# Weight and constant preparation of two attention stages done inside the MLP stages ahead of them, and one VectorE block cut in two

**Profiler page.** One profiled execution on the slowest core, in us unless ns is written; L12 is line 12 of the kernel. 1 busy time (PEld: TensorE's weight loads), 2 busy tenths in 40 slices (PEclk: granted clock), 3 DMA queues, 4 the chain that ended last, 5 costly groups with the idle time before them and its releaser, 6 DMA issues. The chain is left out here.

```text
span 3495.9 us, 71042 instructions
## 1 busy us (share of the span) xinstructions
PE 3108.1 (89%) x26346; PEld 2538.7 (73%) x26346; DVE 2199.0 (63%) x4256; ACT 1692.6 (48%) x3084; POOL 803.5 (23%) x654
## 2 busy tenths in 40 slices
PE   7899999997998979899999698699999999982786
PEld 5777877776897879777777587576777676762676
DVE  4565755665666756567777466566666665658564
ACT  3344434443553445445554354566666665651453
POOL 1222112211112201212222112212121222221443
PEclk8999999998999989999999899899999999995898
DMA  4000000000100000100000101100000000003442
GB/s 157 10 6 6 6 3 6 6 6 23 30 23 15 0 26 0 68 1 0 0 0 0 32 24 31 40 1 0 0 0 0 0 0 0 0 13 112 114 113 51
DMA packets 64656, 80.66 MB, mean 23 GB/s; under 512 B 9666, under 2 KB 56514, under 8 KB 64308
## 3 DMA queue, kind: packets, MB, share of 16 engines
q1 hardware_dynamic: 58436, 71.13, 6.7%
q0 software_dynamic: 6144, 8.52, 1.3%
HBM read 66.80 MB, written 12.85 MB: 23 GB/s over the span
## 5 line engine op out<-in xcount | busy, mean ns | idle before, releaser
L856 POOL TENSOR_TENSOR L0a_prob<-L0a_prob 128x1024 f32<-128x1024 f32 x48 | 117.4, 2446 | 570.5 <-PE L0a_o L1214 570.5
L958 ACT ACTIVATE L0a_prob<-L0a_st 128x512 f32<-128x512 f32 x256 | 138.8, 597 | 201.6 <-PE L0a_st L1181 174.9
L862 POOL TENSOR_TENSOR L3a_shift<-L3a_neg,L3a_mx 128x256 fp32r<-128x256 f32 x128 | 95.7, 747 | 556.2 <-DVE L3a_mx L1439 554.2
L958 ACT ACTIVATE L3a_prob<-L3a_st 128x512 f32<-128x512 f32 x256 | 138.8, 597 | 128.6 <-PE L3a_st L1181 128.6
L1439 DVE TENSOR_REDUCE L0a_mx<-L0a_s 128x2 f32<-128x512 f32 x256 | 164.3, 683 | 39.1 <-PE L0a_s L1157 37.2
L1758 ACT ACTIVATE L2a_prob<-L2a_st 128x512 f32<-128x512 f32 x256 | 132.3, 604 | 116.0 <-PE L2a_st L1798 116.0
L1429 DVE SCALAR_TENSOR_TENSOR L3a_qk_lo<-raw,cols_sb,L3a_qk_hi 128x256 fp32r<-128x256 f32 x256 | 156.4, 650 | 36.5 <-ACT L3a_qk_hi L949 36.5
L1439 DVE TENSOR_REDUCE L3a_mx<-L3a_s 128x2 f32<-128x512 f32 x256 | 163.7, 679 | 18.2 <-PE L3a_s L1157 18.1
L2035 DVE TENSOR_REDUCE L2a_mx<-L2a_s 128x2 fp32r<-128x512 f32 x256 | 163.5, 681 | 15.1 <-PE L2a_s L1798 15.0
L1378 DVE RECIPROCAL L0a_rsum<-L0a_sum 128x256 f32<-128x256 f32 x16 | 28.1, 1758 | 197.8 <-PE L0a_sum L1229 176.2
L1378 DVE RECIPROCAL L3a_rsum<-L3a_sum 128x256 f32<-128x256 f32 x16 | 28.1, 1758 | 174.3 <-PE L3a_sum L1229 155.4
(11 more groups left out here) (611 smaller groups left out, 11502.2 us busy)
## 6 DMA issues: line engine op xcount, KB each, us to landing
raw<-in_moe_w SPq DMA_DIRECT2D x16, 1024.0 KB, 6.2
x_sb<-in_x SPq DMA_DIRECT2D x1, 4096.0 KB, 25.5
L0a_gate<-gate_rows SPq DMA_DIRECT2D x32, 128.0 KB, 3.9
L0m_gate<-gate_rows SPq DMA_DIRECT2D x32, 128.0 KB, 3.8
L2a_gates<-gate_rows SPq DMA_DIRECT2D x2, 2048.0 KB, 12.2
L2m_gate<-gate_rows SPq DMA_DIRECT2D x32, 128.0 KB, 3.8
out_x<-x_sb SPq DMA_DIRECT2D x1, 4096.0 KB, 17.9
token_rows<-x_sb SPq DMA_DIRECT2D x1, 4096.0 KB, 29.7
```

What stands on the lines that cost most here:

```text
L856: nc.gpsimd.tensor_tensor(both[:, :, :, 0:N], both[:, :, :, 0:N], both[:, :, :, N:2 * N], ALU.add).then_inc(halves_done, 1)
L862: nc.gpsimd.tensor_tensor(shift[:, u % 4, :, :, :], neg64[:].unsqueeze(1).unsqueeze(1).to_broadcast([P, 2, TT, 64]), mx[:, u % 2, :, :].un ...
L958: A(prob[:, u % 4, h, :], st_ps[u % 2][h][:], ACT.Exp, scale=64 ** -0.5).then_inc(p_done, 1)
```

**Starting point.**

- time, median of 3 runs: 3499.11 us (3496.8 to 3499.93)
- profiled execution: 3497.69 us, span 3495.9 us
- TensorE busy: 3108.1 us, 89% of the span
- VectorE busy: 2199.0 us, 63%
- ScalarE busy: 1692.6 us, 48%
- GpSimd busy: 803.5 us, 23%
- mean granted clock of TensorE: 0.953

**Reference program.**

```python
# layer 1 ("second"), attention: one head of 256
h = film(rmsnorm(x, norm1_w), cond, film1_w, film1_b)
Q = h @ q_w + q_b;  K = h @ k_w + k_b;  V = h @ v_w + v_b
x = x + softmax(Q @ K.T * 256 ** -0.5) @ V @ proj_w + proj_b
# layer 1, MLP: x = x + gelu(film(rmsnorm(x)) @ mlp_w1 + mlp_b1) @ mlp_w2 + mlp_b2
# layer 2 ("third"), attention: 16 heads of 16, keys masked by node_mask
attn_out = _attention(x, node_mask, qkv_w, proj_w, proj_b)
x = x + gate_msa * _modulate(_layernorm(attn_out), shift_msa, scale_msa)
# layer 2, MLP
mlp_out = gelu(x @ fc1_w + fc1_b) @ fc2_w + fc2_b
x = x + gate_mlp * _modulate(_layernorm(mlp_out), shift_mlp, scale_mlp)
# layer 3 ("fourth"), attention: 16 heads of 64, q and k normalised per head
qkv = (_ln(x, ln1_g, ln1_b) + shift) @ Wqkv.T
q = _ln(q, qn_g, qn_b);  k = _ln(k, kn_g, kn_b)
x = x + softmax(q @ k.T / 8) @ v @ Wout.T
```

**Patch.** Two functions, `heads16_ahead` and `heads64_ahead`, allocate tiles of the next attention stage and return each engine's share of their preparation; `mlp` calls these shares. For L2a these are all weights and constants: SyncE and GpSimd do their share at the start of L1m (GpSimd after its first group; it also clears masks and v, which VectorE did before), ScalarE and VectorE after the last hidden chunk of the last group. For L3a these are the q and k weights: SyncE loads them at the start of L2m, and in the last group ScalarE and VectorE work on one piece behind each hidden chunk. In L1a, `moments` is cut in two: the statistics now come between `modulate` and `x_low`, the rest (`mean_square`) between `x_low` and `o_low`.

```diff
@@ L1a, VectorE, body
                 if more2:
                     modulate(i + 2, False)
-                    x_low(i + 2)
-                o_low(i)
                 if more3:
                     moments(i + 3, False)
+                if more2:
+                    x_low(i + 2)
+                if more3:
+                    mean_square(i + 3)
+                o_low(i)
@@ new, for L3a
+def heads64_ahead(nc, t, g, sem):
+    wq, wk = ([sb(f"L3a_{n}{j}", [P, KD, 1024], F32R) for j in range(2)] for n in ("wq", "wk"))
+    means, raw = sb("L3a_means", [P, 8, 8]), g["raw"]
...
+    def sync_share(sp):
+        for n, (src, dst, _, _) in enumerate(pieces):
+            sp.dma_start(dst, src).then_inc(landed[n], 16)
+    def scalar_share(act, m):
+        if m:
+            act.wait_ge(centred, m)
+            nc.scalar.activation(pieces[m - 1][2], pieces[m - 1][1], ACT.Copy).then_inc(w_hi, 1)
+        if m == MC:
+            act.wait_ge(w_hi, MC)
+    def vector_share(dve, m):
+        V = nc.vector
+        if m < MC:
+            src = pieces[m][1]
+            heads = src.rearrange("p (h d) -> p h d", d=64)
+            dve.wait_ge(landed[m], 16)
+            V.tensor_reduce(means[:, m, :], heads, AX.X, ALU.add).then_inc(summed, 1)
+            dve.wait_ge(summed, m + 1)
+            V.scalar_tensor_tensor(heads, means[:, m, :].unsqueeze(2).to_broadcast([P, 8, 64]), -1.0 / 64, heads,
+                                   ALU.mult, ALU.add).then_inc(centred, 1)
+        if m:
+            dve.wait_ge(w_hi, m)
+            V.tensor_tensor(pieces[m - 1][3], pieces[m - 1][1], pieces[m - 1][2].bitcast(F32), ALU.subtract).then_inc(w_lo, 1)
+        if m == MC:
+            dve.wait_ge(w_lo, MC)
@@ new, for L2a
+def heads16_ahead(nc, t, g, sem):
...
+    def gpsimd_share(pool):
+        G = nc.gpsimd
+        G.memset(spread32[:], 0.0).then_inc(zeroed, 1)
+        for tile in (wq[0], wq[1], wk[0], wk[1], aug_sel, aug, mx):
+            G.memset(tile[:].bitcast(F32), 0.0).then_inc(made, 1)
+        G.memset(masks[:], 0.0).then_inc(made, 1)
+        G.memset(v[:], 0.0).then_inc(made, 1)
...
+    def scalar_share(act, m):
+        A = nc.scalar.activation
+        if m < MC:
+            return
+        act.wait_ge(made, 9)
+        for n, (_, _, src, hi, lo) in enumerate(pieces):
+            act.wait_ge(landed[n], 16)
+            A(hi, src, ACT.Copy).then_inc(w_hi, 1)
+        act.wait_ge(const_in, 16 * 7)
+        A(masks[64:65, :, :], mask_u8[64:65, :, :], ACT.Copy, bias=-MASK_LOW, scale=MASK_LOW).then_inc(w_hi, 1)
+        A(spread[:], spread32[:], ACT.Copy).then_inc(w_hi, 1)
+        act.wait_ge(w_hi, 9)
+    def vector_share(dve, m):
+        V = nc.vector
+        if m < MC:
+            return
+        for n, (_, _, src, hi, lo) in enumerate(pieces):
+            dve.wait_ge(w_hi, n + 1)
+            V.tensor_tensor(lo, src, hi.bitcast(F32), ALU.subtract).then_inc(w_lo, 1)
...
@@ mlp, VectorE, body of a group (ScalarE likewise)
                     if late and not first and m == 5:
                         res.add(i - 1, the_gate)
+                    if ahead and not more:
+                        ahead[3](dve, m)
                 if more:
                     modulate(i + 1)
+                elif ahead:
+                    ahead[3](dve, MC)
                 dve.wait_ge(down_done, i + 1)
```

More of the change, by code:

```diff
@@ L582, in moments, with mean_square @@
                     V.bn_stats(stats[:, tt, :], tile(j * TT + tt)).then_inc(stats_done, 1)
+            def mean_square(j):
                 for tt in range(TT):
@@ L659, in body @@
                     modulate(i + 2, False)
-                    x_low(i + 2)
-                o_low(i)
                 if more3:
                     moments(i + 3, False)
+                if more2:
[3 more added lines that the diff above has]
+                o_low(i)
             moments(0, True)
+            mean_square(0)
             for c in range(KD):
@@ L675, in _ @@
                     moments(1, False)
+                    mean_square(1)
             qk_low(0, 0)
@@ L679, in _ @@
             moments(2, False)
+            mean_square(2)
             x_low(1)
@@ L690, in _ @@
             residual(B - 1)
+def heads64_ahead(nc, t, g, sem):
+    g["ahead"] = ExitStack()
+    sb = lambda n, s, d=F32: g["ahead"].enter_context(nc.sbuf_tensor(n, s, d))
+    wq, wk = ([sb(f"L3a_{n}{j}", [P, KD, 1024], F32R) for j in range(2)] for n in ("wq", "wk"))
+    means, raw = sb("L3a_means", [P, 8, 8]), g["raw"]
+    landed = [sem(f"L3a_w_in{n}") for n in range(8)]
+    summed, centred, w_hi, w_lo = (sem(f"L3a_{x}") for x in ("w_sum", "w_mid", "w_hi", "w_lo"))
+    pieces = []
+    for half in range(2):
+        for name, w in (("L3a_wq", wq), ("L3a_wk", wk)):
+            for k in range(KD):
+                at = slice(512 * half, 512 * half + 512)
+                pieces.append((t[name][k * P:(k + 1) * P, at], raw[:, len(pieces), :], w[0][:, k, at], w[1][:, k, at]))
+    def sync_share(sp):
+        for n, (src, dst, _, _) in enumerate(pieces):
+            sp.dma_start(dst, src).then_inc(landed[n], 16)
+    def gpsimd_share(pool):
+        pass
+    def scalar_share(act, m):
[19 more added lines that the diff above has]
+            dve.wait_ge(w_lo, MC)
+    g["h64"] = (wq, wk)
+    return sync_share, gpsimd_share, scalar_share, vector_share
 def heads64(nc, t, g, nm):
@@ L709, in heads64 @@
         scale_bank = lambda u: turns[(2, 0, 2, 0, 2, 3, 0, 1)[u]]
-        wq, wk, wv = ([sb(f"{n}{j}", [P, KD, 1024], F32R) for j in range(2)] for n in ("wq", "wk", "wv"))
+        wq, wk = g["h64"] if qknorm else ([sb(f"{n}{j}", [P, KD, 1024], F32R) for j in range(2)] for n in ("wq", "wk"))
+        wv = [sb(f"wv{j}", [P, KD, 1024], F32R) for j in range(2)]
         wo = [sb(f"wo{j}", [P, U, D], F32R) for j in range(2)]
@@ L732, in heads64 @@
             spread_q = sb("spread_q", [P, U * P], F32R)
-            means, eps_col = sb("means", [P, 8, 8]), sb("eps_col", [P, 1])
+            eps_col = sb("eps_col", [P, 1])
         else:
@@ L752, in heads64 @@
         if qknorm:
-            summed, centred, consts = sem("summed"), sem("centred"), sem("consts")
+            consts = sem("consts")
             raw_done, sq_done, var_done, lnv_done, rstdq_done, rqhi_done, rqlo_done = (
@@ L758, in heads64 @@
         pieces = []
-        for half in range(2):
+        for half in range(2 * gated):
             for j, (name, w) in enumerate((("_wq", wq), ("_wk", wk))):
@@ L1088, in qk @@
                 def qk(c, j=i):
-                    if first and c == 4:
+                    if gated and first and c == 4:
                         pe.wait_ge(lo_done, 8)
@@ L1322, in _ @@
             pe.wait_ge(made, 2 + 2 * PAIRS)
-            pe.wait_ge(lo_done, 4)
+            if gated:
+                pe.wait_ge(lo_done, 4)
             body(0, True, False)
@@ L1540, in remainder @@
                 V.tensor_tensor(pieces[n][3], pieces[n][1], pieces[n][2].bitcast(F32), ALU.subtract).then_inc(lo_done, 1)
[L1542 to L1555, removed]
+            for n in range(len(pieces)):
+                remainder(n)
             dve.wait_ge(pre, 2)
@@ L1569, in _, with sync_share, gpsimd_share @@
                 add(B - 1)
+def heads16_ahead(nc, t, g, sem):
+    nm, U = "L2a", 4
+    g["ahead"] = ExitStack()
+    sb = lambda n, s, d=F32: g["ahead"].enter_context(nc.sbuf_tensor(n, s, d))
+    MASK_HIGH, MASK_LOW = float(2 ** 100), float(2 ** 77)
+    stage = sb("L2a_stage", [P, 3072])
+    wq, wk = ([sb(f"L2a_{n}{j}", [P, KD, 16, 32], F32R) for j in range(2)] for n in ("wq", "wk"))
+    wv = [sb(f"L2a_wv{j}", [P, KD, 16, 16], F32R) for j in range(2)]
+    wo = [sb(f"L2a_wo{j}", [P, U, D], F32R) for j in range(2)]
+    spread, sum_sel = sb("L2a_spread", [P, U * P], F32R), sb("L2a_sum_sel", [P, 32])
+    spread32 = sb("L2a_spread32", [P, U * P])
+    aug_sel, aug, neg_r = sb("L2a_aug_sel", [P, P], F32R), sb("L2a_aug", [P, 512], F32R), sb("L2a_neg_r", [P, P], F32R)
+    mask_u8, masks = sb("L2a_mask_u8", [P, B, N], U8), sb("L2a_masks", [P, B, N])
+    v, mx = sb("L2a_v", [P, TT, 16, 32]), sb("L2a_mx", [P, 2, TT, P], F32R)
+    y_bias = sb("L2a_y_bias", [P, D])
+    landed = [sem(f"L2a_landed{n}") for n in range(7)]
+    w_hi, w_lo, made, zeroed, const_in = (sem(f"L2a_{x}") for x in ("w_hi", "w_lo", "made", "zeroed", "const_in"))
+    padded = lambda w, k: w[:, k, :, 1:17]
+    wide = lambda a, b: stage[:, a:b]
+    pieces = []
+    for n, (name, w) in enumerate((("_wq", wq), ("_wk", wk))):
+        for k in range(KD):
+            at = 256 * (2 * n + k)
+            flat = wide(at, at + 256)
+            pieces.append((t[nm + name][k * P:(k + 1) * P, :], flat, flat.rearrange("p (h d) -> p h d", d=16),
+                           padded(w[0], k), padded(w[1], k)))
+    for k in range(KD):
+        flat = wide(1024 + 512 * k, 1536 + 512 * k)
```

(83 more changed lines are left out.)

**Predicted.** The prediction took TensorE to set the pace inside stages, with weight preparation costing only where TensorE idles for it. Gains of 11, 14 and 7 less a loss of 8 gave 24 us, so 3475 us, range 3464 to 3487.

**After the run.** The edit saved 0.64% of the run time.

The changed kernel takes 3474.74 us (median of 4 runs, 3472.87 to 3478.18) against 3497.95 us for the kernel before beside it (3495.74 to 3499.93): a ratio of 0.9936, with a 95% interval of 0.992 to 0.9951, so 23 us or 0.6% faster. The profiled execution has a span of 3476.4 us, 19.5 us shorter than before's 3495.9 us.

What follows compares the result with a forecast made beforehand.

Steps and rivals of the forecast that it cites:

- The head of third attention, forecast 11 us: Before third attention's first q/k product: TensorE's 13.14 us idle time shrinks as constants move into second's MLP; gain 11 us.
- Second attention, forecast 7 us: In second attention's batches: split moments fill VectorE's gaps, and TensorE's residual wait of 0.66 us a batch goes; gain about 7 us.
- Fourth attention, forecast 14 less 8 us: At fourth attention's head ScalarE starts q/k near 2192 instead of 2206.22, gain 14 us; third's MLP's last iteration loses 8 us.
- The forecast path: End of third's MLP: VectorE's h remainder 7 ends near 2175 instead of 2164, delaying the last down chunk; loss 8 us.

**Why the prediction was right in its time and wrong in two of its terms.**

**The main cause.** The kernel is 23 us faster chiefly because second attention's batches take 9.70 us instead of 11.07: with the split of the moments put alone into the kernel before, it took 3479.4 us against 3496.6 us, 17 us less. Fourth attention's weights made ahead bring 6 us (alone: 3490.4 us). Third attention's constants made ahead bring no measurable gain (alone: 3499.4 us against 3496.6 us), as what they win at the head of third attention is lost in second's MLP.

**The forecast time.** It was 3475 us and 3474.74 us was measured. The sum was 11 + 14 + 7 - 8 = 24 us. That the two agree so closely is luck, as two of its errors cancelled: L1a was mis-sized by 10 us, and a loss of 13 us in L1m was missing.

**The head of third attention, forecast 11 us.** Right as far as it went. TensorE's wait of 13.14 us ahead of the first q/k product became 1.41 us, and from ScalarE's last rounding of x in L1m to that product it takes 11.6 us less. The prediction also said that ScalarE and VectorE need about 8 us, inside the last down projection. They do: ScalarE's share of the last group runs for 7.2 us, from 1448.33 to 1455.5, and VectorE is idle for 4.08 us after its own.

**The cost of GpSimd's share, not in the sum.** This is a step that failed. The prediction followed ScalarE and VectorE into the last group, but it priced GpSimd's clears of the new tiles, which run in the first group of L1m, at nothing. There they met VectorE's four tensor_scalar operations for the next group's xn. These took 16.18 us instead of 3.28, and the group 13.4 us more. When the clears waited until xn was written, the four took 3.27 us and the kernel 3461.7 us, 13 us less. No load explains it: the DMA engines moved nothing from 1277 us on, and the operations were held up until 1287.3.

The Trainium skill, in "SBUF — State Buffer", section "Who interferes with whom", says that a tensor_scalar in a 2-port mode and a GpSimd instruction lock each other out for a whole instruction, and that VectorE's operations with two SBUF inputs contend only with a GpSimd instruction that reads SBUF. The traces agree with both: 16.18 us beside the clears for tensor_scalar from SBUF to SBUF (no view says in which mode it ran), and an unchanged 0.69 us for the remainders of h, two SBUF inputs beside the same clears. The second of the four fits one whole instruction: 3.67 us beside a clear of 3.53. The first does not, and here the measurement decides over the page: it took 11.94 us, through the addition to x and ten clears without a wait between them, of which the longest is 3.51 us. It ended at 1283.05, just after GpSimd's first wait on a semaphore of its own, between 1282.90 and 1282.96. That this wait is what let VectorE in is likely, but no run here varied it.

**Second attention, forecast 7 us, measured 17 us.** The mechanism was right and the size was not. The prediction took TensorE's recorded wait for the residual, 0.66 us a batch, for all that could be won, and put it at about 7 us, where 16 batches of 0.66 us make 10.6. Both were too small: a batch became 1.37 us shorter, twice the recorded wait. The waits of TensorE's weight loads show the whole. In the kernel before, from 1100 to 1225 us (the last line is ScalarE's):

```profile
PEld L1a_y_ps L469 <- issue: 10.0, 12, 0.8
...
PE L1a_y_ps L469 <- DVE x_sb L640: 7.9, 12, 0.7
PEld L1a_pt_ps L514 <- ACT L1a_prob L423: 5.8, 22, 0.4
...
ACT L1a_prob L423 <- DVE L1a_nmx L619: 32.7, 11, 3.0
```

The columns are the sum of the waits, how often, and the longest. TensorE's weight loads (PEld) stand idle 0.83 us a batch ahead of the product that the residual holds up (the view names no releaser), and 0.53 us, in two waits, for ScalarE's exponentials: 1.36 us together. The exponentials wait 3.0 us a batch for the maxima, which stood behind the moments. In the changed kernel, from 1100 to 1215 us, no wait of TensorE is recorded, and ScalarE's is 1.6 us:

```profile
ACT L1a_prob L423 <- DVE L1a_nmx L622: 19.3, 12, 1.6
```

What counts is the time from the end of ScalarE's half of o to the first maximum, in which VectorE makes the other half, the remainder o_low, and whatever of the moments stands there. x_low below is the remainder of a later batch's transposed input. The batch follows it one for one:

| order in VectorE's program | from ScalarE's half of o to the maxima | batch |
|---|---|---|
| moments whole, behind o_low (before) | 2.33 us | 11.07 us |
| only the statistics moved ahead of x_low, the rest behind o_low | 1.49 us | 10.23 us |
| moments whole, between x_low and o_low | 1.06 and 1.71 us in turn, 1.39 on average | 10.12 us on average |
| split (the change) | 0.97 us | 9.70 us |

In each row the batch is 8.73 to 8.74 us longer than the time beside it. With the split TensorE's matmuls have no idle time left in a batch, so whether less than 0.97 us would bring more is not shown. The two orders in the middle were expected to gain nearly as much as the split, because TensorE or VectorE had time to spare; they gained 12.7 and 10.0 us instead of 17.

**Fourth attention, forecast 14 less 8 us.** Right in both sizes. From the last take of L2m (VectorE reading the last down product) to ScalarE's first q/k chunk in L3a it takes 20.9 us instead of 35.3, 14.4 us less. From ScalarE's last rounding of x in L2m to that take it takes 35.6 us instead of 27.3, 8.3 us more. The forecast path, down products that wait for VectorE's last remainder of h, makes 6.8 of these: that remainder ends 10.5 us later, and the last down product 6.8 us later. The other 1.5 us have a cause that the prediction did not name. VectorE's last remainder of the q/k weights took 2.69 us instead of 0.68, beside an addition of GpSimd's that reads SBUF, and kept VectorE from the take after the products were done:

```profile
2165.60 2.63 POOL L2270 TENSOR_TENSOR x_sb<-x_sb,L2m_gate 128x1024 f32<-128x1024 f32 x1 [19.30 <-DMA L2m_gate<-gate_rows]
```

A further 1.9 us were gained between the first chunk and the first rq, a tile of the q and k normalisation, so the trace gains 8.0 us; the timed runs with this part alone gain 6.2 us.

**L2a itself, forecast no difference, 5 us slower in the profiled execution.** The prediction had no term for this. Two things are seen in the traces. In all three kernels that make third attention's constants ahead, an undisturbed batch of L2a takes 28.75 to 28.80 us; in the kernel before, and with the split or fourth attention's weights alone, it takes 28.65 to 28.68. That is 0.1 us a batch, 1.5 us in all, and its cause stays open. Most of the rest is two batches of 30.3 us in which the granted clock of TensorE was 0.94, between batches at 1.00. The view by stretch of the changed kernel (length, then busy time and count of PE, PEld, DVE, ACT, POOL, then the granted clock, the DMA share and GB/s):

```profile
1508.30:1537.30 29.00, 27.76 (x312) 22.12 (x312) 21.03 (x38) 14.48 (x27) 7.96 (x8) 1.00 0.01 2
1537.30:1567.60 30.30, 29.25 (x312) 23.70 (x316) 21.26 (x38) 14.52 (x28) 7.95 (x8) 0.94 0.00 0
1567.60:1596.30 28.70, 27.65 (x312) 22.09 (x312) 21.04 (x38) 14.48 (x27) 7.93 (x8) 1.00 0.00 0
```

Batches of this kind also occur in other kernels: two in the one with the split alone, none in the kernel before. There is one trace of each kernel, so whether they belong to a kernel or to an execution stays open.

**What to carry to other kernels.**

Work put ahead of its stage is free only where the engines that get it are idle and no engine beside them is held up; look at GpSimd's share as closely as at the others, above all at long runs of clears beside VectorE's tensor_scalar on SBUF, and at GpSimd's additions beside VectorE operations with two SBUF inputs. One wait that held such clears back for 1.09 us was worth 13 us here. The recorded wait of TensorE's matmuls, 0.66 us a batch, was here half of what an earlier release brought; the waits of its weight loads, 1.36 us, were all of it. Look at both, and for the chain that comes back once per iteration. In it, place small VectorE operations in gaps behind another engine, in pieces that fit the gaps.

**What the runs showed that was not expected.**

- A VectorE tensor_scalar of 128x256 f32, which takes 0.34 us undisturbed, lasted 11.94 us beside a GpSimd addition and the run of clears behind it, of which none took more than 3.51 us. Beside the addition alone, 2.40 us, it takes 2.5 us, and that was so in the kernel before. VectorE's tensor_tensor operations of 128x512 stayed at 0.69 us beside the same clears, but one took 2.69 us beside a GpSimd addition.
- A GpSimd clear of one partition, 1x4096, takes as long as that of all 128: 3.53 us against 3.51 us. The number of partitions made no difference here.
- The parts tried alone add up to 17.2 + 6.2 - 2.8 = 20.6 us, and 23.2 us was measured for the whole (3497.95 less 3474.74). The intervals are wide enough for the difference.
